# A decoder layer on one core: the context Gram matrix as three fp32r products, the last batch's normalisations in single row tiles, and the first period and the end in another order

## The edit

The transposed context is copied out of PSUM in two pieces, high (ScalarE) and low (VectorE, a subtraction), laid into the memory of `placing`, and the Gram matrix becomes high x high, high x low and low x high in fp32r. The last period has an order of its own on every engine, and the last attend of the last batch follows it. The last batch is projected out in single row tiles, the first tile with its residual added by a product with the identity; each tile is normalised as it comes. The identity is added to the diagonal of the last Gram matrix on GpSimd, so that the residual of the context attention is part of the product and its statistics are read from PSUM. The transposes of the normalised batches 0 and 1 move behind the last context product, and ten filling transposes go. In the first period `placed`, `distances` and the transposes of batch 1 stand in another order, and the third normalisation takes its variance and power for four row tiles at a time, with VectorE closing two pairs and not one. The diff, cut to its core:

```diff
-        cT = square[:, 0:C, :]
+        cT_pieces = placing[:].rearrange("p a h s -> p a (h s)")
+        cT_high, cT_low = cT_pieces[:, 0:C, :], cT_pieces[:, C:2 * C, :]
...
@@ -521,15 +533,20 @@
             def context_gram(n, i):
 
                 if i == 0:
-                    pe.wait_ge(cT_act, n + 1)
-                    pe.wait_ge(cT_dve, n + 1)
+                    pe.wait_ge(cT_dve, 2 * n + 1)
+                    pe.wait_ge(cT_act, 2 * n + 2)
                 if i == 2:
                     pe.wait_ge(gram_act, 3 * n + 1)
                 for j in ((0,), (1, 3), (2,))[i]:
                     w, at = S - P * j, CTX_AT[j] - i * S
+                    dst, here, rest = m_ps[i % 2][:, at:at + w], slice(j * P, (j + 1) * P), slice(j * P, S)
                     for k in range(C):
-                        last = mm(m_ps[i % 2][:, at:at + w], cT[:, k, j * P:(j + 1) * P],
-                                  cT[:, k, j * P:S], start=(k == 0), stop=(k == C - 1))
+                        mm(dst, cT_high[:, k, here], cT_high[:, k, rest], start=(k == 0), stop=False)
+                    for k in range(C):
+                        if j == 0 and k == C - 1:
+                            pe.wait_ge(cT_dve, 2 * n + 2)
+                        mm(dst, cT_high[:, k, here], cT_low[:, k, rest], start=False, stop=False)
+                        last = mm(dst, cT_low[:, k, here], cT_high[:, k, rest], start=False, stop=(k == C - 1))
                 last.then_inc(gram_mm, 1)
...
+            def project_out_last(b):
+
+                pe.wait_ge(gram_act, 3 * B)
+                dst = (z_ps[:, 0:E], m_ps[0][:, 0:E], m_ps[1][:, 0:E], m_ps[1][:, E:2 * E])
+                mm(dst[0], ident[:], x2b[:, T * b, :], start=True, stop=False)
+                pe.wait_ge(oT_half, 1)
+                for t in range(T):
+                    if t == 2:
+                        pe.wait_ge(oT_act, past(2 * b + 2))
+                    for c in range(C):
+                        last = mm(dst[t], oT[:, c, t * P:(t + 1) * P], wo_sb[:, c, :], start=(c == 0 and t > 0), stop=(c == C - 1))
+                    if t != 2:
+                        last.then_inc(wo_rows, 1)
+
...
                 pe.wait_ge(gram_masked, b + 1)
-                dst = (m_ps[0][:, 0:E], m_ps[0][:, E:2 * E], z_ps[:, 0:E], o_ps[:, 0:E])
                 for j, tiles in ((0, (0, 1, 2, 3)), (1, (1, 2, 3)), (2, (2, 3)), (3, (3,))):
                     pe.wait_ge(normed, 8 * b + j + 1)
                     for t in tiles:
                         at = CTX_AT[j] + P * (t - j)
-                        last = mm(dst[t], gram[:, at:at + P], x1[:, j, :], start=(j == 0), stop=(j == t))
+                        last = mm(s_ps[t // 2][:, t % 2 * S:t % 2 * S + E], gram[:, at:at + P], x1[:, j, :], start=(j == 0), stop=(j == t))
                         if t == j == 1:
-                            last.then_inc(xat_mm, 1)
-                last.then_inc(xat_mm, 1)
+                            last.then_inc(ac_mm, 1)
+                last.then_inc(ac_mm, 1)
...
                     attend_context(n - 1, 0, prep)
-                else:
-                    x2_transposed(0)
-                    x2_transposed(1)
-                    attend_context_last(n - 1)
...
+            def last_period(n):
+
+                distances(n, 0)
+                attend(n - 1, 3)
+                values(n, 0)
+                distances(n, 1)
+                values(n, 1)
+                project_out(n - 1, 0, True)
+                distances(n, 2)
+                project_out(n - 1, 1, True)
+                distances(n, 3)
+                attend(n, 0)
+                distances(n, 4)
+                attend_context(n - 1, 0)
+                distances(n, 5)
+                attend_context(n - 1, 1)
+                attend(n, 1)
+                ctx_transposed(n, 0, False)
+                ctx_transposed(n, 1, False)
+                distances(n, 6)
+                context_gram(n, 0)
+                distances(n, 7)
+                context_gram(n, 1)
+                attend(n, 2)
+                context_gram(n, 2)
...
+            placed(2, 0)
+            distances(0, 1, True)
+            placed(2, 1)
             x_transposed(1, 0, False)
-            distances(0, 1, True)
-            placed(2, 0)
-            placed(2, 1)
+            placed(3, 0)
+            distances(0, 2, True)
+            placed(3, 1)
             x_transposed(1, 1, False)
-            distances(0, 2, True)
-            placed(3, 0)
-            placed(3, 1)
+            distances(0, 3, True)
             pe.wait_ge(w_parts, 3)
             values(0, 0, True)
...
-            period(B - 1, True, False)
-            period(B, False, False)
-
-
-            pe.wait_ge(added, past(4 * B))
+            last_period(B - 1)
+            attend(B - 1, 3)
+            project_out_last(B - 1)
+            attend_context_last(B - 1)
+            pe.wait_ge(last_added, 2)
+            x2_transposed(0)
+            x2_transposed(1)
+            pe.wait_ge(staged, 1)
             x2_transposed(2)
-            idled(10, z_ps)
+            pe.wait_ge(staged, 2)
             pe.wait_ge(amax_column, 1)
-            pe.wait_ge(ones_row_set, 1)
             tr(banks[5][0:1, 0:P], fin[:, 0:1], ident[:]).then_inc(amax_row, 1)
             pe.wait_ge(amax_top, 1)
+            pe.wait_ge(ones_row_set, 1)
             mm(banks[4][:, 0:1], ones_row, top, start=True, stop=True).then_inc(amax_spread, 1)
...
+            def last_period(n):
+
+                exps(n, 0)
+                heads_out(n - 1, 1)
+                values(n, 0)
+                exps(n, 1)
+                values(n, 1)
+                for p in range(2, 6):
+                    exps(n, p)
+                heads_out(n, 0)
+                ctx_transposed(n, 0)
+                ctx_transposed(n, 1)
+                exps(n, 6)
+                context_gram(n, 0)
+                exps(n, 7)
+                context_gram(n, 1)
+                context_gram(n, 2)
...
+            place(2)
+            exps(0, 1)
             x_transposed(1, 0, True)
-            place(2)
-            exps(0, 1, (1, 2))
+            place(3)
             exps(0, 2, (0,))
             x_transposed(1, 1, True)
-            place(3)
             exps(0, 2, (1, 2))
+            exps(0, 3, (0, 1))
             act.wait_ge(const_pool, 2)
             values(0, 0, True)
-            exps(0, 3, (0, 1))
...
+            def ctx_transposed(pb, c, first=False):
+                dve.wait_ge(cT_act, 2 * pb + c + 1)
+                if not first:
+                    dve.wait_ge(gram_mm, 3 * pb)
+                nc.vector.tensor_tensor(cT_low[:, c, :], m_ps[c][:], cT_high[:, c, :].bitcast(F32), ALU.subtract).then_inc(cT_dve, 1)
 
...
+                ln_sums(n - 1, 1, 1)
+                ln_out(n - 1, 1, 0)
+                ctx_transposed(n, 0)
+                ctx_transposed(n, 1)
+                ln_out(n - 1, 1, 1)
+                clamp(n, 12)
+                clamp(n, 13)
+                clamp(n, 14)
+                clamp(n, 15)
+                largest(n - 1)
+
+            def last_norms(b):
+
+                def twice(row):
+                    return row.rearrange("p (e a) -> p e a", a=1).to_broadcast([P, E, 2])
+
+                def sums(k, rows):
+                    nc.vector.bn_stats(last_stats[:, k, :], rows).then_inc(last_seen, 1)
+                    dve.wait_ge(last_seen, k + 1)
+                    nc.vector.tensor_scalar(last_var[:, 2 * k:2 * k + 2], last_stats[:, k, 2:6:3], 1.0 / E, EPS, ALU.mult, ALU.add).then_inc(last_var_ready, 1)
+
+                def rows_out(dst, src, k, i):
+                    nc.vector.tensor_scalar(dst, src, last_stats[:, k, 1 + 3 * i:2 + 3 * i], last_rstd[:, 2 * k + i:2 * k + i + 1],
+                                            ALU.subtract, ALU.mult).then_inc(normed, 1)
+
+                dve.wait_ge(wo_rows, 1)
+                sums(0, twice(z_ps[:, 0:E]))
+                dve.wait_ge(wo_rows, 2)
+                nc.vector.tensor_tensor(y[:, 1, :], m_ps[0][:, 0:E], x2b[:, T * b + 1, :], ALU.add).then_inc(last_added, 1)
+                dve.wait_ge(xat_mm, past(2 * b))
+                dve.wait_ge(last_rstd_ready, 1)
+                rows_out(x1[:, 0, :], z_ps[:, 0:E], 0, 0)
+                dve.wait_ge(last_added, 1)
+                sums(1, twice(y[:, 1, :]))
+                dve.wait_ge(wo_rows, 3)
+                nc.vector.tensor_tensor(y[:, 2:4, :], m_ps[1][:].rearrange("p (t e) -> p t e", e=E), x2b[:, T * b + 2:T * b + 4, :],
+                                        ALU.add).then_inc(last_added, 1)
+                dve.wait_ge(last_rstd_ready, 2)
+                rows_out(x1[:, 1, :], y[:, 1, :], 1, 0)
+                dve.wait_ge(last_added, 2)
+                sums(2, y[:, 2:4, :].rearrange("p t e -> p e t"))
+                dve.wait_ge(last_rstd_ready, 3)
+                for i in range(2):
+                    rows_out(x1[:, 2 + i, :], y[:, 2 + i, :], 2, i)
```

(165 more changed lines are left out.)

63 lines of the change are left out of this document (26 added, 37 removed).

## The computation

```python
def attn(q, Wq, Wk, Wv, Wo, gamma):            # 16 heads, D = 16
    dist = maximum(q_norm - 2.0 * qk + swapaxes(k_norm, -2, -1), 0.0)
    scores = exp(-gamma[None, :, None, None] * SCALE * dist)
    scores = where(triu(ones((S, S)), k=1), scores, 0.0)
    out = einsum('bhst,bhtd->bhsd', scores, vh)
    return out.transpose(0, 2, 1, 3).reshape(B, S, H * D) @ Wo

def xattn(Q, K):
    scores = einsum('btd,bsd->bts', K, K) * tril(ones((S, S)))
    return Q + einsum('bts,bsd->btd', scores, Q)

def ffn(x, weight, bias):                      # fp8 fake quantisation, one scale per tensor
    return einsum('bsd,od->bso', fake_quant_fp8(x), fake_quant_fp8(weight)) + bias

x = layernorm(x + attn(x, Wq, Wk, Wv, Wo, gamma))
x = layernorm(x + xattn(x, context))
x = layernorm(x + ffn(x, weight, bias))
```

## The kernel as it stood

| what | before |
|---|---|
| time, median of 3 runs | 230.64 us (230.37 to 231.01) |
| profiled execution: its time, its span | 230.6 us, 228.9 us |
| TensorE matmul, busy | 203.5 us (89%) |
| VectorE, busy | 157.8 us (69%) |
| ScalarE, busy | 141.1 us (62%) |
| GpSimd, busy | 114.7 us (50%) |
| chain that ended last, TensorE's share | 64% |
| chain, the Gram's line (L531) | 8% |
| row statistics of two tiles (L1124, VectorE), mean of 16 | 706 ns |
| power for the reciprocal deviation (L1440, GpSimd), mean of 16 | 792 ns |
| normalised row tile out (L1146, VectorE), mean of 32 | 437 ns |
| product of the output projection (L599, plain fp32), 64 instructions | 15.3 us |

### Its profile

How to read it: one execution, slowest core, us unless ns; L and a number is a source line. 1 busy time by engine, 2 the same in 40 slices (tenths; PEclk the granted TensorE clock), 3 DMA queues, 4 the chain that set the end, 5 groups by cost and what they waited for, 6 DMA issues and landing times.

```text
span 228.9 us, 4041 instructions
## 1 busy us (share of the span) xinstructions
PE 203.5 (89%) x1405; PEld 134.9 (59%) x1405; DVE 157.8 (69%) x259; ACT 141.1 (62%) x231; POOL 114.7 (50%) x198
## 2 busy tenths in 40 slices
PE   6997999989999999999999999999979989869630
PEld 6653676565486557456857584577546558734220
DVE  3875765549548796793497967547995907779992
ACT  3776986984576697726886776477866223143074
POOL 7900573145634338626443674373688452242851
PEclk9999999997999999999999999999999999988996
DMA  5649897998970069949913698497000000000037
GB/s 181 202 154 259 154 234 286 212 312 174 162 170 0 3 239 216 244 160 180 150 33 135 211 193 291 100 166 123 4 0 1 3 0 0 3 0 0 0 108 258
DMA packets 16130, 30.46 MB, mean 133 GB/s; under 512 B 1616, under 2 KB 9168, under 8 KB 14768
## 3 DMA queue, kind: packets, MB, share of 16 engines
q1 hardware_dynamic: 15568, 29.70, 52.2%
q10 hardware_dynamic: 544, 0.52, 0.7%
HBM read 16.65 MB, written 13.11 MB: 130 GB/s over the span
## 4 chain that ended last, share of the span: by engine, by line
PE 64%; DVE 14%; ACT 8%; issue 6%; POOL 4%; DMA 2%; ACTq 0%; DVEq 0%
PE o_ps L582 15%; PE m_ps L531 8%; PE s_ps L538 7%; PE m_ps L413 7%; PE m_ps L599 6%; PE m_ps L498 4%; PE m_ps L629 3%; POOL e_sb L1422 2%; PE m_ps L518 2%; DVE e_sb L1100 2%; ACT x2b L1038 2%; DMA e_sb<-in_L_attn_Wk 2%; PE z_ps L538 2%; ACT e_sb L877 2%; DVE y L1113 1%
## 5 line engine op out<-in xcount | busy, mean ns | idle before, releaser
L1100 DVE TENSOR_SCALAR e_sb<-e_sb,clamp_hi,clamp_lo 128x1280 f32<-128x1280 f32 x64 | 60.7, 983 | 29.9 <-ACT e_sb L885 29.8
L1422 POOL TENSOR_SCALAR_AFFINE_SELECT e_sb<-e_sb 128x384 f32<-128x384 f32 x64 | 47.1, 737 | 61.7 <-DVE e_sb L1100 61.6
L877 ACT ACTIVATE e_sb<-s_ps 128x1024 f32<-128x1024 f32 x32 | 33.1, 1035 | 13.5 <-PE s_ps L538 13.1
L582 PE MATMUL o_ps<-e_sb,v_sb 128*32 128x128 f32 (+3 forms) x512 | 38.6, 436 | 2.0 <-POOL e_sb L1425 2.0
L885 ACT ACTIVATE e_sb<-s_ps 128x1024 f32<-128x1024 f32 x32 | 33.6, 1049 | 0.0
L582 PEld LDWEIGHTS o_ps<-e_sb,v_sb 128*32 128x32 f32 x512 | 14.9, 109 | 23.0 <-issue 16.8
L538 PE MATMUL s_ps<-q_stack,k_stack 52*128 52x512 f32 (+2 forms) x192 | 27.8, 353 | 0.7 <-ACT e_sb L885 0.5
L538 PEld LDWEIGHTS s_ps<-q_stack,k_stack 52*128 52x128 f32 x192 | 19.0, 184 | 11.3 <-issue 7.0
L1425 POOL TENSOR_SCALAR_AFFINE_SELECT e_sb<-e_sb 128x128 f32<-128x128 f32 x64 | 23.1, 361 | 0.0
L538 PE MATMUL z_ps<-q_stack,k_stack 52*128 52x256 f32 x64 | 21.0, 328 | 0.0
L531 PE MATMUL m_ps<-square 128*128 128x512 f32 (+3 forms) x64 | 18.9, 450 | 0.8 <-DVE square L1106 0.7
(11 more groups left out here) (230 smaller groups left out, 372.4 us busy)
## 6 DMA issues: line engine op xcount, KB each, us to landing
piece_dram<-piece SPq DMA_DIRECT2D x14, 512.0 KB, 3.5
k_stack<-piece_dram SPq DMA_DIRECT2D x14, 384.0 KB, 5.8
q_stack<-piece_dram SPq DMA_DIRECT2D x14, 384.0 KB, 8.5
piece_dram<-piece SPq DMA_DIRECT2D x14, 256.0 KB, 2.9
x2b<-in_x SPq DMA_DIRECT2D x4, 512.0 KB, 6.1
c_in<-in_ctx SPq DMA_DIRECT2D x4, 512.0 KB, 7.5
out_x<-x2b SPq DMA_DIRECT2D x8, 256.0 KB, 2.1
k_stack<-n_piece SPq DMA_DIRECT2D x28, 8.0 KB
```

Source lines behind the costliest of these rows:

```text
L582: last = mm(o_ps[32 * q:32 * q + 32, 0:w], v_sb[:, j, head(n), :], e_sb[:, slot, KEY_AT[j]:KEY_AT[j] + w], start=(g % 2 == 0 and j == 3), ...
L877: act_fn(e_sb[:, slot:slot + 2, 0:S], s_ps[0][:].rearrange("p (h s) -> p h s", h=2), ACT.Exp).then_inc(exp_done, 1)
L1100: nc.vector.tensor_scalar(e, e, clamp_hi[:, head(h):head(h) + 1], clamp_lo[:, head(h):head(h) + 1], ALU.min, ALU.max).then_inc(clamped, 1)
L1422: g.affine_select(out=blocks, in_=blocks, compare_op=ALU.is_gt, fill=0.0, base=0, pattern=[[0, 3], [-1, P]], channel_multiplier=1)
```

## A guess before measuring

TensorE was taken to bound the kernel until the last attend, then a chain through VectorE, GpSimd and TensorE. Savings of 2 + 1 + 2.5 + 0.3 + 0.5 = 6.3 us, about 0.4 lost in new waits, gave 224.7 us (221.5 to 228.0).

## Timing with the edit

Faster: a run takes 3.0% less time than it did.

The changed kernel takes 224.17 us (median; 224.03 to 224.45) where the kernel before took 230.82 us in the same comparison: a ratio of 0.9704, 95% interval 0.9662 to 0.9745. The prediction said 224.7 us.

What follows compares the result with a forecast made beforehand.

Steps and rivals of the forecast that it cites:

- The Gram: Gram products on TensorE's path: three fp32r products in 4.0 us for 4.55, about 0.5 us in each of four batches, 2 us.
- the extra copy and subtraction hide: Ahead of the Gram: the added copy and subtraction hide behind the first products; no size of its own.
- The last period: Last period with scores: TensorE idle 1.5 and 0.5 us in two stretches; the new order recovers about 1 us.
- The last normalisations: From the last projection's start to the maximum: 14.9 us falls to about 12.4, so 2.5 us saved.
- the context product ends about 2 us earlier: Last batch's normalisations: with single tiles, the context product ends about 2 us earlier than 197.46.
- The end: Closing of the last rows: ScalarE does one pair less, VectorE one more; 0.3 us saved.
- VectorE does the same statistics and one more pair: At the end: VectorE's statistics unchanged plus one more pair, ScalarE one pair less; counted at 0.3 us saved.
- The first period: Reordering of the first period, counted at 0.5 us saved.
- The rivals named in the prediction: Last period's masks late and grouped powers delaying last closings, together over 6 us: 232 us; chance of slower 0.07.

## Review

### Why the prediction was right, and where its terms were wrong

The time was right: 224.17 us measured, 224.7 predicted. The main cause is the shorter path from the last period with scores on, not the arithmetic of the Gram. Of the 6.4 us that the span lost (228.9 to 222.5), 4.2 lie there: the order of the last period 1.1, the last batch's normalisations 1.9, the end (variances and closings) 1.9, of which 0.7 went into the last stores. The Gram in fp32r gave 1.4. The remaining 0.7 lie ahead of the end of the first Gram: 1.1 lost up to the first attend, 1.8 won from there.

Undone one at a time, the normalisations cost 1.46 us of time (225.63), the end 1.16 (225.33), the last period's order 2.1 (226.29, with executions from 225.46 to 227.01) and the Gram 0.44 (224.61), while the first period's order undone gained 0.96 (223.21). These five need not add up to the whole, and do not. Only with the last period's order undone is the interval of the ratio to before (0.975 to 0.9875) clear of the changed kernel's (0.9662 to 0.9745); the sizes below rest on the stages, each read from one profiled execution of each kernel.

**The Gram, predicted 2 us, measured 1.4.** Each of four batches was to save 0.5 us, three fp32r products taking 4.0 us for 4.55 in plain fp32. The products were priced rightly: they take 4.09 us, and 3.83 in the first batch, where those in plain fp32 take 4.32. The mis-sized step is "the extra copy and subtraction hide". In the first batch ScalarE's copies take 1.10 us on the chain ahead of the Gram, where one copy took 0.49 with the Gram put back to fp32, and the Gram begins 0.50 us later behind the first attend, so its 0.49 us are gone. Comparing the changed kernel with itself, Gram in fp32 again: 1.10 us for the second and third Gram, 0.33 for the last, nothing for the first.

**The last period, predicted 1 us beside the Gram, measured 0.8 to 1.1.** The old order has a wait of 1.5 us of TensorE for GpSimd's masks ahead of an attend; the new one has 0.3. With the old order put back the wait was 1.5 us again, and the last attend ended 0.83 us later in its stage. Reading an idle stretch of the engine that bounds the stage and claiming half of it was the right reading. The prediction had looked at VectorE, busy 4.93 of 5 us beside it; the wait itself ended with GpSimd's masks.

**The last normalisations, predicted 2.5 us, measured 1.7 to 1.9.** The mechanism held: statistics began 1.04 us behind the projection's start instead of 2.73, and the sum inside the product took two additions out. The mis-sized step is "the context product ends about 2 us earlier". From the projection's start it ended at 9.1 us (192.96 - 183.88) where it took 10.4 (197.46 - 187.05), 1.3 us sooner; the rest of the 1.7 us by which the statistics began sooner was lost behind them, where one more round stands. A round goes from VectorE's statistics over GpSimd's power and back. The changed kernel makes three before the last rows, with statistics beginning at 184.92, 187.29 and 189.31 us, where the kernel before made two, and each takes 2.0 to 2.4 us, that of a single tile no less than that of two. For the statistics the reason is in the kernel, which reads a single tile twice (`twice(...)`); the first tile's and then that of the last two:

```profile
184.92 0.70 DVE L1315 BATCH_NORM_STATS2 last_stats<-z_ps 128x6 f32<-128x512 f32 x1 [4.31 <-PE z_ps L627]
...
189.23 0.70 DVE L1315 BATCH_NORM_STATS2 last_stats<-y 128x6 f32<-128x512 f32 x1
```

No run tried statistics of 256 elements. Behind the product the chain now runs through the transposes that were moved there and ScalarE's copies of them, which end at 197.23 us, 0.14 behind the maximum.

**The end, predicted 0.3 us, measured 1.9 less 0.7.** The step that failed is "VectorE does the same statistics and one more pair". I had priced ScalarE's closings and taken the small operations for nothing. From the spread of the maximum to the last closed row the kernel before took 22.64 us and the changed one 20.71, and with the old end put back 22.64 again. There the path is VectorE's: the last statistics end 20.37 us behind the spread before and 18.42 after, 1.95 sooner, and from there to the last closed row it is 2.3 us in both. Some 0.7 of the 1.95 us are shorter waits of VectorE while GpSimd subtracts: 2.5 us in the kernel before (a variance 1.36 us for 0.23 elsewhere, a difference 2.60 for 1.22), 1.8 in the changed one (a variance 0.77, a shift 1.38 for 0.15). The rest goes with fewer small operations: ahead of the last statistics stand three variances of 0.23 us and three shifts of 0.15 less, 1.1 us by their durations.

The waits can be seen: a variance of four values a partition took 0.77 us and ended 0.03 us after GpSimd's subtraction, a shift 1.38 us and ended 0.02 after the next; the same difference that took 2.59 us beside a subtraction, with the old end put back, took 1.22 without. The Trainium skill, "SBUF — State Buffer", section "SBUF: two separate sides", says that VectorE and GpSimd share a port pair as "an exclusive lock, not a bandwidth split". The trace agrees: 1.38 us against 0.15 for the same kind of shift beside no subtraction. The 0.7 us that was lost is in the stores: ScalarE and VectorE now close the last eight row tiles within 2 us, and the transfers last 3.9 us behind that instead of 3.2; with the old end put back it is 3.2 again.

**The first period, predicted 0.5 us gained, measured 1.1 us lost up to the first attend.** The step that failed is the term itself: I had given the reordering a gain without a row of the trace for it. It makes TensorE wait, for ScalarE's exponentials among others: busy 1.78 of the 3 us from 27 to 30, where the old order is busy 2.85. In the changed kernel's profile the granted clock then fell from 2.4 to 1.2 GHz around 31 to 34 us, and the six products of a projection took 2.45 us:

```profile
32.10 2.45 PE m_ps L425 x6
```

With the Gram in fp32, the same new order and the same 1.78 us, the clock stayed at 2.4 GHz, the six products took 1.38 us, and the first attend began at 35.87 instead of 37.36 us. With the old order put back the clock stayed up too, the first attend began at 36.17, and the whole took 223.21 us, 0.96 less. The fall stands in four of the five profiles with the new order (first attend at 37.03 to 37.36) and in neither of the two with the old one (36.26 and 36.17). So the order alone is ahead by 0.3 us, and it loses by the lower clock that in most profiles follows its idle time. The Trainium skill, "TensorE: Matmul & The Clock Gate", section "What's actually happening", says that the clock is set by how busy TensorE has lately been, and knows just these two levels. The trace agrees, with grants of 1.00 and 0.50 in stretches of 1 us and values between only at the edges of the fall. What decides that one execution falls and another does not stays open here.

From the first attend to the end of the first Gram it was 21.35 us before and 19.52 after. This is not the order's gain: with the old order put back it was 19.51. In the kernel before the clock fell around the first Gram (the third column from the right in the first row), and its 16 plain fp32 products took 5.28 us:

```profile
51.00:54.00 3.00, 2.98 (x10) 1.75 (x9) 2.35 (x4) 1.99 (x3) 0.04 (x1) 0.53 0.58 156
```

```profile
52.33 5.28 PE m_ps L531 x16
```

At 2.4 GHz the same 16, in the changed kernel with the Gram in fp32, took 4.32: 0.96 us of the 1.8 is the clock. The other 0.88 is the Gram's earlier start there, 15.19 us behind the first attend for 16.07. The rows of the kernel before show the second transpose of the context behind the last distances, at the lower clock as well; that it stands earlier now was not undone by itself.

So the sum was right because errors met. The end was 0.9 us better than its term, and the Gram and the normalisations were worse by 0.6 each. The first period's order lost, and 1.8 us that no term had made up for it, more than half of them from a fall of the clock in the profile of the kernel before. That part is luck: where the clock falls was in no term, and whether it falls there in every execution no trace shows. The rivals named in the prediction did not occur: TensorE waits 0.3 us for late masks in the last period, and VectorE begins its last closings without idle time, where it stood idle for 0.67 us before.

### What to carry to other kernels

A term without a row of the trace behind it is a guess even where it is small: the one reordering that was valued so turned out a loss of 1 us. In a closing phase count the small operations of the bounding engine as you count the large ones: six of 0.15 to 0.23 us fewer ahead of the last statistics were 1.1 us by their durations here. When a step is cut into smaller tiles, look whether its instructions became shorter: here a single tile's statistics took the 0.70 us of two. An order that lets TensorE wait in a stretch can be paid twice, once in the wait and again in the lower clock behind it, so look at the granted clock by stretch in every run before comparing times that differ by a per cent.

### What was not expected of the hardware

The price of a fall of the clock in the first period is 1.2 to 1.5 us here (first attend at 37.03 to 37.36 us with it and at 35.87 without, in the same order), as much as whole parts of this change moved. An fp32r product of 128 columns takes 0.11 us, as long as one of 256 at 0.11 to 0.12, while 384 take 0.17 to 0.18 and 512 take 0.23 to 0.24: the short product is dearer by the column, as the prediction had it, but only to that floor. VectorE's smallest operations are held like its large ones: beside a GpSimd operation a variance of two values a partition took 0.83 us for 0.21, and that alone made the stage behind the last attend 0.6 us longer when the last period's old order was put back.
